# Two attentions in 32 by 32 TensorE tiles, epsilon inside the statistics, and a reordered head of a selective scan

## What was changed

Scores are computed with queries of which only even or only odd heads are kept (`parity`), one pair of heads (32 rows) by 32 tokens a matmul, each pair into a bank of its own. The values are multiplied block by block, 32 tokens by 32 columns, without `pbd`, and the results go to four banks, one for each quarter of the tokens. VectorE sums queries or keys straight from the bank. Epsilon enters the statistics as a constant third triple that the aggregation takes in, and the separate addition goes. B and C stay fp32 through the turn and the spread. Absolute value, exponential and logarithm of the softplus go chunk by chunk; VectorE makes all three products `du` and the first scan input, GpSimd the other eleven.

```diff
+        mid = ctx.enter_context(nc.psum_tensor("mid", [P, 4 * 512], F32))
+        B += [mid[:, 512 * n:512 * (n + 1)] for n in range(4)]
+        B.append(ctx.enter_context(nc.psum_tensor("bank7", [P, 512], F32)))
+
+        quarters = mid[0:HALF, :].rearrange("p (g c) -> p g c", g=4)[:, :, 0:64].rearrange("p g (h i) -> p h g i", h=2)
+
+
+        def by_quarter(ap):
+            return ap.rearrange("p h (g i) -> p h g i", g=4)
+
+        def scores_of(m):
+            return mid[:, 512:].rearrange("q (p c) -> q p c", p=3)[:, :, 64 * m:64 * (m + 1)].rearrange(
+                "q p (k i) -> q p k i", k=2)
...
                 pe.wait_ge(other_ready, n + 1)
-                pe.wait_ge(hx_ready, (2, 5)[n])
-                for g in range(4):
-                    for m in range(2):
-                        a = 32 * g
-                        ins = mm(scores[a:a + 32, m * HH * 32:(m + 1) * HH * 32], qk[:, 1, m, a:a + 32],
-                                 hx[:, m, :, a:a + 32], n == 0, n == 0 or m == 1)
+                pe.wait_ge(hx_ready, n + 1)
+                for m in range(2):
+                    for p in range(3):
+                        r = slice(32 * p, 32 * p + 32)
+                        for g in range(4):
+                            a = slice(32 * g, 32 * g + 32)
+                            ins = mm(B[4 + p][a, 64 * m:64 * (m + 1)], other[r, m, a], hx[r, m, :, a],
+                                     n == 0, n == 0 or m == 1)
                 ins.then_inc(s_mm, 1)
                 if n == 0:
-                    pe.wait_ge(vx_ready, 1)
-
-                    mm(B[4][:, 0:HEADS * 32], ident, neg.unsqueeze(1).broadcast_to([P, HEADS, 32]), True, False)
-                    keep_warm(2, B[5])
+                    keep_warm(2, B[1])
                 else:
+                    residual(1)
                     step_weights(1, B[0])
-                    keep_warm(3, B[5])
-
-                pe.wait_ge(pbd_ready, (6, 10)[n])
+
                 pe.wait_ge(vx_ready, n + 1)
-                for h in range(HEADS):
-                    half, pair, k = h // HH, h % HH // 2, h % 2
-                    ins = mm(B[5][32 * pair:32 * pair + 32, half * T:(half + 1) * T], vx[:, h, :], pbd[:, h, :],
-                             k == 0, k == 1)
-                    if n == 1 and h == HH - 1:
+                if n == 0:
+                    pe.wait_ge(masked, 2)
+                for half in range(2):
+                    if n == 1:
+                        pe.wait_ge(pm_turned, half + 1)
+                    if n == 1 and half == 1:
 
                         pe.wait_ge(rs_ready, 1)
                         for m in range(2):
-                            spread_sums = mm(B[7][0:HALF, m * T:(m + 1) * T],
+                            spread_sums = mm(B[2][0:HALF, m * T:(m + 1) * T],
                                              rsx[:, m * HALF:(m + 1) * HALF], ident)
                         spread_sums.then_inc(rs_spread, 1)
+                    for k in range(2):
+                        for p in range(3):
+                            h = half * HH + 2 * p + k
+                            for g in range(4):
+                                a = slice(32 * g, 32 * g + 32)
+                                ins = mm(B[3 + g][32 * p:32 * p + 32, 32 * half:32 * half + 32], vx[a, h, :],
+                                         (pm, pmT)[n][a, h, :], k == 0, k == 1)
...
+            pe.wait_ge(bcf_ready, 1)
+            nc.tensor.transpose(B[1][0:2 * STATE, 0:T], bcf[:, :], ident).then_inc(bc_turned, 1)
             project(2 * CH - 1)
-
-            pe.wait_ge(bc3_ready, 1)
-            nc.tensor.transpose(B[1][:, :].bitcast(BF16)[0:HALF, 0:T], bc3[:, :, :].rearrange("p a s -> p (a s)"),
-                                identb[:, :]).then_inc(bc_turned, 1)
-            pe.wait_ge(bcT_ready, 1)
+            pe.wait_ge(bcT_ready, 2)
 
             def spread(g, part_):
 
                 bank_ = CS[g % 2] if part_ else BS
                 for j in range(SG):
                     s = part_ * STATE + g * SG + j
-                    ins = mm(bank_[:, j * T:(j + 1) * T], pick[:, s:s + 1].broadcast_to([HALF, P]), bcT[:, :])
+                    ins = mm(bank_[:, j * T:(j + 1) * T], ident[:, s:s + 1].broadcast_to([P, P]), bcT[:, :])
...
             spread(1, 1)
             pe.wait_ge(b_copied[0], 1)
+            pe.wait_ge(first_dbu, 1)
             spread(1, 0)
-            pe.wait_ge(z_ready, 1)
             keep_warm(8, B[7])
             mm(B[7][:, 0:DIM], ident, h3[:, :], True, False)
+            pe.wait_ge(z_ready, 1)
             for n in range(TILES):
                 sum_states(n)
+                if n < CH - 1:
+                    keep_warm(2, B[4])
...
-                act.wait_ge(qk_mm, 2 * n + 1)
-                act.activation(qk[:, 0, :, :], halves(B[1]), ACT.Copy).then_inc(qk_ready, 1)
-                act.wait_ge(qk_ready, n + 1)
-                for h in range((4, 2)[n]):
-                    ins = act.activation(hx[:, :, h, :], qk[:, 0, :, :], ACT.Copy,
-                                         scale=cst[0:HALF, C_HEAD + h:C_HEAD + h + 1])
+                if n == 0:
+                    act.wait_ge(parity_ready, 1)
+                    act.wait_ge(first_summed, 1)
+                else:
+                    act.wait_ge(qk_mm, 3)
+                for k in range(2):
+                    ins = act.activation(hx[:, :, k, :], halves(B[1]), ACT.Copy, scale=parity[0:HALF, k:k + 1])
...
-                    for a in (P // 2, P - 32):
-                        r = slice(a, a + 32)
-                        for i in range(2):
-                            c = slice(i * SEQ, (i + 1) * SEQ)
-                            act.activation(pbd[r, :, a + i * SEQ:a + (i + 1) * SEQ],
-                                           B[3][r, 0:HEADS * 32].rearrange("p (h j) -> p h j", h=HEADS)[:, :, c],
-                                           ACT.Copy, scale=mask[r, i * SEQ:i * SEQ + 1]).then_inc(pbd_ready, 1)
+                    for i in range(2):
+                        c = slice(i * SEQ, (i + 1) * SEQ)
+                        ins = act.activation(pm[:, :, :].rearrange("q (m p k) i -> q m p k i", m=2, p=3)[:, :, 2, :, c],
+                                             B[6][:, 0:4 * 32].rearrange("q (m k i) -> q m k i", m=2, k=2)[:, :, :, c],
+                                             ACT.Copy, scale=mask[:, i * SEQ:i * SEQ + 1])
+                    ins.then_inc(masked, 1)
+                    act.wait_ge(pv_mm, 1)
+                    act.activation(by_quarter(oT[:, :, :]), quarters, ACT.Copy).then_inc(o_ready, 1)
...
+                    act.wait_ge(inverse_ready, 1)
+                    act.activation(rsx[:, :].rearrange("p (h d) -> p h d", d=HD),
+                                   sums[:, :].unsqueeze(2).broadcast_to([P, HEADS, HD]), ACT.Copy).then_inc(rs_ready, 1)
...
+            magnitude(0)
+            exponential(0)
+            magnitude(1)
+            logarithm(0)
+            exponential(1)
+            magnitude(2)
+            logarithm(1)
+            exponential(2)
+            logarithm(2)
...
+            def statistics_and_eps(src):
+
+                norms[0] += 1
+                ch.link(V.bn_stats(st[:, 0:6], src))
                 V.memset(idle[:, :], 0.0)
-                ch.link(V.bn_aggr(mv[:, :], st[:, :]))
+                V.bn_aggr(mv[:, :], st[:, :]).then_inc(var_ready, 1)
+                dve.wait_ge(rstd_ready, norms[0])
...
-            dve.wait_ge(qk_ready, 1)
-            summed = ch.step(V.tensor_reduce(l1[:, 0, :], qk[:, 0, :, :].rearrange("p m (b n) -> p (m b) n", n=SEQ), AX.X, ALU.add,
-                                    apply_absolute_value=True))
-            ch.after(summed)
+            dve.wait_ge(qk_mm, 1)
+            V.tensor_reduce(l1[:, 0, :], by_image(B[1][0:HALF, 0:2 * T]), AX.X, ALU.add, apply_absolute_value=True
+                            ).then_inc(first_summed, 1)
+            dve.wait_ge(first_summed, 1)
...
+            for p in range(2):
+                ins = V.tensor_tensor(pm[:, :, :].rearrange("q (m p k) i -> q m p k i", m=2, p=3)[:, :, p, :, :],
+                                      B[4 + p][:, 0:4 * 32].rearrange("q (m k i) -> q m k i", m=2, k=2),
+                                      mask.unsqueeze(1).unsqueeze(1).broadcast_to([P, 2, 2, 32]), ALU.mult)
+            ins.then_inc(masked, 1)
...
-            ch.link(V.tensor_reduce(mx[:, :], scores, AX.X, ALU.max))
             for m in range(2):
                 hh = slice(m * HH, (m + 1) * HH)
-                V.tensor_tensor(pm[:, hh, :], scores[:, hh, :], mx[:, hh].unsqueeze(2).broadcast_to([P, HH, 32]),
-                                ALU.subtract).then_inc(sm_in, 1)
+                most = mx[:, hh].rearrange("q (p k) -> q p k", k=2)
+                ch.link(V.tensor_reduce(most, scores_of(m), AX.X, ALU.max))
+                V.tensor_tensor(pm[:, hh, :].rearrange("q (p k) i -> q p k i", k=2), scores_of(m),
```

(142 more changed lines are left out.)

99 lines of the change are left out of this document (31 added, 68 removed).

## The computation

```python
# layer 0: patches -> 192 channels, then h = LN(h + attn(h)), 12 heads of 16, 16 tokens an image
q, k = q / max(sum_n |q|, EPS), k / max(sum_n |k|, EPS)
out = einsum('bhnd,bhde->bhne', q, einsum('bhnd,bhne->bhde', k, v))
out = out @ w_proj.T + b_proj
...
# then h = LN(h + ffn(h)): a softmax attention, and 8 experts of which the best 2 are weighted
att = softmax(einsum('bhqd,bhkd->bhqk', q, k) * hd ** -0.5)
x = x + einsum('bhqk,bhkd->bhqd', att, v) @ proj_w + proj_b
...
# layer 1: a selective scan over 384 channels with 16 states, then gated experts
Bm = softmax(xp[..., :16]); Cm = xp[..., 16:32]
delta = softplus(xp[..., 32:] @ W_dt + b_dt)
def step(h, t):
    dt, Bt, Ct, ut = t
    h = exp(dt[:, :, None] * A) * h + dt[:, :, None] * Bt[:, None, :] * ut[:, :, None]
    return h, einsum('bs,bds->bd', Ct, h)
...
```

## Baseline

| | |
|---|---|
| median of three runs | 144.8 us (143.48 to 158.16) |
| the profiled execution | 143.17 us, span 141.2 us on the slowest core |
| spans of the eight cores | 138.5 to 141.2 us |
| TensorE busy | 124.8 us (88%), 23.4 us of it matmuls on the constant |
| VectorE, ScalarE, GpSimd busy | 68.5, 61.0, 27.5 us |
| chain that ended last | PE 45%, issue 18%, DVE 10%, DMA 9%, POOL 8%, ACT 4% |

### Its profile

How to read it: one execution, slowest core, us unless ns; L and a number is a source line. 1 busy time by engine, 2 the same in 40 slices (tenths; PEclk the granted TensorE clock), 3 DMA queues, 4 the chain that set the end, 5 groups by cost and what they waited for, 6 DMA issues and landing times.

```text
span 141.2 us, 2513 instructions; the slowest of 8 cores (138.5 to 141.2 us)
## 1 busy us (share of the span) xinstructions
PE 124.8 (88%) x949; PEld 95.2 (67%) x949; DVE 68.5 (48%) x200; ACT 61.0 (43%) x181; POOL 27.5 (20%) x39
## 2 busy tenths in 40 slices
PE   7999869989998999999999998996977858799960
PEld 2343537745854589899999993983566746489950
DVE  0047743533564463111020115465899999438762
ACT  3053321641635158541706600589868874022110
POOL 1011005303301500000000001005999640100001
PEclk9999999999999999999999999997799999999995
DMA  3799999999999999999840000000000000000000
GB/s 92 161 294 295 293 251 292 247 312 378 279 359 347 330 329 296 232 218 223 200 132 0 5 0 0 0 0 5 0 0 0 5 0 0 5 0 0 0 0 28
DMA packets 5181, 19.78 MB, mean 140 GB/s; under 512 B 969, under 2 KB 1618, under 8 KB 4466
## 3 DMA queue, kind: packets, MB, share of 16 engines
q1 hardware_dynamic: 5170, 19.63, 48.9%
HBM read 19.53 MB, written 0.10 MB: 139 GB/s over the span
## 4 chain that ended last, share of the span: by engine, by line
PE 45%; issue 18%; DVE 10%; DMA 9%; POOL 8%; ACT 4%; SPq 4%; POOLq 0%; ACTq 0%
PE bank L339 44%; DMA late<-in_tok_w 9%; POOL w L1350 5%; DVE w L1198 3%; SPq L307 2%; POOL rstd L1299 2%; DVE w L1210 1%; ACT early L793 1%; DVE st L975 1%; SPq L306 1%; ACT early L804 1%; POOL w L1345 1%; DVE h L980 1%; DVE pmT L1059 0%; PE bank L517 0%
## 5 line engine op out<-in xcount | busy, mean ns | idle before, releaser
L339 PE MATMUL bank<-const-bfloat16-1.0 128*128 128x512 bf16 x77 | 23.4, 433 | 0.9 <-PEq L1453 0.8
L1299 POOL TENSOR_TENSOR rstd<-ve,half_neg 128x1 f32<-128x1 f32 x7 | 3.9, 564 | 75.9 <-DVE ve L985 64.4
L830 ACT ACTIVATE he<-bank,cst 128x128 f32<-128x128 f32 x48 | 13.2, 374 | 12.5 <-PE bank L339 12.5
L339 PE MATMUL bank<-h2T,w 128*128 128x128 f32 (+1 forms) x192 | 18.6, 281 | 0.0
L339 PEld LDWEIGHTS bank<-h2T,w 128*128 128x128 f32 (+1 forms) x192 | 17.2, 189 | 1.2 <-issue 0.2
L339 PE MATMUL bank<-w,cst 128*128 128x128 f32 x96 | 13.6, 287 | 4.6 <-DVE w L1210 4.4
L1350 POOL TENSOR_TENSOR w<-b_sb,w 128x512 f32<-128x512 f32 x12 | 15.1, 1280 | 11.7 <-ACT b_sb L874 11.6
L339 PE MATMUL bank<-w,he 128*128 128x192 f32 x96 | 16.1, 326 | 0.0
L339 PEld LDWEIGHTS bank<-w,cst 128*128 128x128 f32 x96 | 11.5, 191 | 6.8 <-DVE w L1210 6.8
L339 PEld LDWEIGHTS bank<-w,he 128*128 128x128 f32 x96 | 15.5, 190 | 0.0
L1198 DVE TENSOR_TENSOR_SCAN w<-bank,w 128x512 f32<-128x512 f32 x12 | 14.6, 1219 | 1.7 <-POOL w L1350 1.7
(11 more groups left out here) (215 smaller groups left out, 158.8 us busy)
## 6 DMA issues: line engine op xcount, KB each, us to landing
w<-in_w SPq DMA_DIRECT2D x4, 1152.0 KB, 26.3
w<-in_w1a SPq DMA_DIRECT2D x4, 768.0 KB, 23.2
late<-in_tok_w SPq DMA_DIRECT2D x6, 480.0 KB, 9.7
late<-in_f SPq DMA_DIRECT2D x2, 864.0 KB, 26.2
w<-in_w1b SPq DMA_DIRECT2D x4, 384.0 KB, 23.4
qkv_w<-in_qkv SPq DMA_DIRECT2D x2, 432.0 KB, 16.8
f_w<-in_f SPq DMA_DIRECT2D x1, 864.0 KB, 28.1
xdt_wT<-in_xdt_wT SPq DMA_DIRECT2D x1, 576.0 KB, 14.2
```

The source lines that it names most:

```text
L339: return nc.tensor.matmul(o, l, r, start=first, stop=last)
L830: ins = act.activation(he[e % len(he)][:, m, :], HID[unit % len(HID)][:, k * T:(k + 1) * T], ACT.Gelu, bias=b1[:, e * HM + m:e * HM + m + 1])
L1299: G.tensor_tensor(rstd[:, n:n + 1], ve[:, n:n + 1], half_neg[:, n:n + 1], ALU.pow).then_inc(rstd_ready, 1)
```

## Forecast, written ahead of the run

The prediction took the length of one dependent chain on every core as the bound. Terms -0.2 - 0.9 - 0.2 + 0.8 gave about 0.5 us less, 144.8 to 144.3 us; with a steadier clock 144.0 us, between 141.3 and 146.2 us.

## Measured

Change in run time: +2.3%.

The changed kernel takes 146.34 us (146.25 to 147.1, four runs) against 144.36 us (median of four runs); the ratio is 1.0226 (95% interval 1.0191 to 1.0261). Times here are medians of all runs, while ratios and intervals leave out the runs in which one die ran long at a lower clock or that lay over 1.5% above the fastest, so a ratio is not the quotient of two medians. It is slower by about 2%, where 144.0 us was forecast, within 141.3 to 146.2 us; whether it is slower by more than 2%, the interval leaves open.

The account below looks back on a forecast made before the run.

Parts of the forecast that it names:

- the second attention: no gain, and none lost: Second attention: mask copies go, but sums and turns queue on VectorE and step weights hold TensorE; net 0 us.
- a clock that stays up: Whole kernel: a clock held up through denser fp32 work could add a little gain, from 144.3 to 144.0 us.
- one chain: Every core: the kernel is one dependent chain with weights loading behind it, and only the chain's length counts.
- the 0.5 us of the sum: Whole kernel: -0.2 - 0.9 - 0.2 + 0.8, about 0.5 us less, from 144.8 to 144.3 us.
- the first attention ends about 0.2 us earlier: First attention: copies save 0.8 and 0.4 us; 96 value records take 1.9 us, scores 0.2 us more; 0.2 us less.
- 0.9 us less for the norms: Norms: four times the epsilon addition, 0.15 us, and its hand-over, 0.07 us, leave the chain; 0.9 us less.
- the scan stage costs 0.6 us net: Scan stage: 0.2 us less before the first scan, against 0.8 us more from fp32 spreads in the loop.
- 0.2 us forecast: Scan stage before the first scan: about 1.5 us of waits saved, but VectorE queues and ScalarE decays leave 0.2 us less.
- 0.4 us at each: Scan loop: longer fp32 spreads delay B's copy and the decays, about 0.4 us twice; 0.8 us more.
- The way to the other side: Both attentions: small tiles do not overlap, 35 ns a record, some 3 us lost, 147 us; slower by over 2% given 0.1.

Follow-up runs that it names:

- the doubled filling: Kernel before, each filling matmul of the attentions made eight small constant ones (368 pairs for 23), after a run with four: 147.29 us against 143.16 us, ratio 1.0239.

## Review

### Why the prediction was wrong

**The step that failed: "the second attention: no gain, and none lost".** Behind it stood a sum that counted the 32 by 32 matmuls only by their time on TensorE and put at nothing what it takes to bring their instructions there. This is the main cause: in the second attention TensorE runs out of instructions. In the changed kernel it stops inside a run of equal matmuls that wait for nothing, 127 loads and 127 matmuls after the stop before, for 3.47 us on the slowest core (2.46 and 2.67 us on two others), and goes on about 1.5 us after a packet of instructions has landed, while the weights fill all DMA engines. With the weights held back the same kernel has no such stop on any core and takes 12.1 us for the second attention on all eight, against 19.4 us on the slowest. With the old attentions and 368 pairs of load and small matmul on a constant in place of 23 large ones that fill waits, none a 32 by 32 tile, all eight cores stop (0.87 to 3.06 us) and the kernel is 2.4% slower. With the attentions changed and nothing else, the same stop comes back, up to 3.20 us, and the ratio is 1.0118 (1.0013 to 1.0224). One part stays open: with that filling and the weights held back, six of eight cores still stopped, for 0.78 to 1.14 us.

In the traces the packets of instructions are 16,384 bytes each, nine on queue 8, and the two stops of a core lie 254 loads and matmuls apart. This fits the Trainium skill, page "Runtime: NRT & Kernel Launch", section "Instruction fetch mechanics", by which instructions are refilled in blocks of 16 KiB, 256 instructions. The same section calls the cost of passing from one block to the next "mostly hidden"; here the measurement decides otherwise: up to 3.47 us.

**The stop costs twice.** Late in the idle 3.47 us the clock fell to 1.2 GHz and was granted so from 44.7 to 51.5 us, while the five cores that stopped for 1.38 us or less kept 2.4 GHz until the last 2.1 us of their spans. The second attention of the slowest core took 19.40 us and that of a core of the same run without a stop 12.43 us: 7.0 us, of which 4.5 us are waits for issue; the rest goes with the lower clock. The forecast also had "a clock that stays up" help a little. In the scan stage that came true: in the profiled run before, three cores had the lower clock there for 3.4 us, and two of them took 1.0 us longer for the stage than the others; in the one after, none had it.

**The slowest core decides.** The prediction worked on one chain and took it for all cores. Five of eight cores got faster (137.1 to 139.2 us; each of the five by 0.1 to 2.7 us), three lost 3.8 to 5.1 us against their own time before, and the metric takes the worst. In each of the four runs two to four cores took over 143 us, and not the same ones each time. From the first turn of the first attention to the end, the cores without a long stop took 115.5 to 116.7 us, where before six took 117.7 us: what the change was meant to do was worth up to 2.2 us, more than the 0.5 us of the sum, and the stops took it away.

**Step "the first attention ends about 0.2 us earlier": right in sign, mis-sized.** The matmuls with the values were put at 20 ns a record, 1.9 us; 96 took 1.01 us, less than the 24 before (1.10 us), and the scores took 0.72 us where before they took 0.88 us, and not 0.2 us more. From its first turn to that of the second attention the stage went from 11.77 to 10.24 us, 1.5 us less on every core; the two terms make 1.25 us of the 1.3 us that were missing. Of small tiles the Trainium skill says in "TensorEngine Tiling (Array Packing)", section "Key Properties", that different tiles can load weights and multiply in parallel. The trace agrees, with a record every 10 ns or so; how much of that is due to the tiles it does not show, as wider records overlap too. It is just this speed that uses up the instructions.

**The second attention, apart from the stop.** Without a stop it went from 13.40 to 12.43 us (12.1 us with idle DMA engines), about 0.2 us of it in the norm; so "no gain" was wrong as well.

**Step "0.9 us less for the norms": too high.** A norm gained about 0.15 to 0.2 us and not 0.22 us: the time from the start of the aggregation to that of GpSimd went from 0.45 to 0.26 us. The addition of 0.15 us left the chain with the hand-over in front of it, 0.03 us, while the one of 0.07 us to GpSimd stayed.

**Step "the scan stage costs 0.6 us net": close.** On undisturbed cores the stage went from 36.5 to 37.2 us with a norm in it, so about 0.8 us without. The first scan came 0.17 us earlier, against 0.2 us forecast. The copies of B in the loop came 0.54 us and then another 0.61 us later, as the sum had it (a spread longer by 0.56 us). Of that VectorE paid about 1.0 us at the first copy and 0.3 us at the second, not 0.4 us at each, and it had gained another 0.4 us by then. Epsilon, fp32 spread, softplus order and first scan input without the attentions measured a ratio of 0.9987 (0.9937 to 1.0036): nothing that can be told from noise.

**The way to the other side** named small tiles that do not overlap (35 ns a record, 147 us). The time came out near it by luck, through another mechanism; its price for a record was off by a factor of three.

### What to carry to other kernels

Count instructions as well as columns: while bulk loads fill the DMA engines, a stage that cuts matmuls into many small ones can run ahead of the packets that bring its instructions, and it shows as TensorE idle for "issue" in the middle of a run of equal records. What helped the stage here was to keep the loads away from it (12.1 us on every core), but holding all of them back made the kernel 155 us; a shorter hold was not run. Compare all cores, since the stop hits only some of them and the slowest sets the time.

### What the runs showed of the hardware that was not expected

- A stop of TensorE sits at a fixed count of its loads and matmuls (693 and 947 before it with the small tiles, 694 or 695 with the doubled filling, in another part of the program); only its length varies between cores (none to 3.47 us), with the time at which the packet gets through. In none of the traces did a core pass such a place less than 1.2 us after its packet had landed. With idle DMA engines the second attention ran through on all eight cores.
- The dose matters. The first attention has 87 matmul records before the change, 189 after it, 164 with four small matmuls for each filling one and 252 with eight, each with its load, in 10.2 to 12.2 us where nothing stops. The 87 and the 164 gave no stop over 0.35 us, the 189 stopped six of eight cores by the start of the second attention or in it, and the 252 stopped all eight.
- After an idle 1.62 us on core 5 the clock was lower from 35.5 to 38.9 us, while core 0 kept it after 1.07 us; all three cores that stood for 2.46 us or more in the second stop lost it. With the doubled filling one core lost it with a stop of 1.69 us and another kept it with one of 1.97 us, so the length of the stop alone does not decide.
- 32 by 32 fp32 records with 32 columns came at about 10 ns each (96 in 1.01 us), with 64 columns at 15 ns (48 in 0.72 us); 128 by 32 ones with 64 columns at about 18 ns (64 in 1.13 us).
